# A transformer layer's finishing stage, with the next group's front among the present group's running sums

### Which function is being tuned?

```python
# x: (32, 64, 128) = 2048 tokens; o: the cross-attention's result per head
x_out = x + o @ li1_w + li1_b                                # proj, keep
h = gelu(_ln(x_out, ln3_g, ln3_b) @ li2_w + li2_b)           # norm 0, turn 0, hid
x = x0 + x3 + x_out + h @ li3_w + li3_b                      # mlp, added
xn = layernorm(x)                                            # norm 1, turn 1
Q, K, V = lin(xn, Wq, bq), lin(xn, Wk1, bk1), lin(xn, Wv, bv)        # qkvz
Wacc = cumsum(einsum('blhd,blhe->blhde', K, V), axis=1)      # sum 0 to 3
O1 = einsum('blhd,blhde->blhe', Q, Wacc)
E = xn[:, 1:] - O1[:, :-1]                                   # next
k2 = sigmoid(lin(xn[:, :-1], Wk2, bk2) / sqrt(128) * 0.02)
q2 = -leaky_relu(-Q[:, :-1] / sqrt(8), 0.02)                 # prev
WE = cumsum(einsum('blhd,blhe->blhde', k2, E), axis=1)       # sum 4 to 7
O2 = einsum('blhd,blhde->blhe', q2, WE)
x = x + lin(O1 + shifted(O2), Wp, bp)                        # y, turn 2, lin
h = layernorm(layernorm(x)) * ln_gamma + ln_beta             # norm 2, turn 3
probs = softmax(h @ router_w.T)                              # logits
out = x + silu(h @ q(shared_w1)) @ q(shared_w2).T \
        + top_prob * (silu(h @ q(expert_w1)[top]) @ q(expert_w2)[top].T)   # up, down
```

### What was edited?

The list of steps becomes a FRONT for group 0 and a BODY for each group x, in which a step belongs to group x (`this`, `halves`), to group x + 1 (`then`) or to group x - 1 (`up`, `down`, `logits`). The next group's projection, norm 0, feed-forward, norm 1 and QKVZ stand among the present group's sums and behind them. All nine downs stand in one body. The banks are shared out anew: the sums have two of their own, which up and down use as second banks only behind the sums; up 0 to 5 and down 0 to 2 have one bank each, except in the tail. Norm 2 and the transposes behind it get their own tiles and semaphores (`m0`, `mT`, `late_norms`). GpSimd's part of a norm is a step by itself (`power`). The matmuls and their shapes stay the same.

```diff
         nT = sb("nT", [P, GN])
-        hT = sb("hT", [P, GN])
-        hT_parts = sb("hT_parts", [P, 2, GN], F16)
+        mT = sb("mT", [P, GN])
+        hT = nT
+        hT_parts = sb("hT_parts", [P, 2, 2, GN], F16)
...
-        norms = Norms(nc, sb, var_ready, rstd_ready, 3, "f")
-        TURNS = 4
+        norms = Norms(nc, sb, var_ready, rstd_ready, 2, "f")
+        late_norms = Norms(nc, sb, late_var_ready, late_rstd_ready, 1, "g")
...
-        RING, SUMS, TURN = 4, 6, 7
+        UP, DOWN, RING, HALVES, SUMS, TURN = 0, 1, 2, 4, 6, 7
...
-        up = lambda *ns: [("up", n) for n in ns]
-        down = lambda e: [("down", e)]
-        several = lambda kind, *ns: [(kind, n) for n in range(*ns)]
-        halves = lambda *ns: [("sum", n, h) for n in range(*ns) for h in range(2)]
-        T1 = [("t1", q, q) for q in range(3)]
-        T2 = [("t2", q, q + 3) for q in range(5)]
-        OPENING = several("proj", GT) + [("keep",)] + T1 + T2
-        late = lambda e: [("late", e)]
-        BODY = [("moments", 0)] + late(6) + [("apply", 0)] + late(7) + [("turn", 0), ("logits",)] + several("hid", FT) + late(8) + [("mlp",)]
-        BODY += [("moments", 1)] + several("proj", GT) + [("apply", 1), ("keep",), ("turn", 1), ("next",)]
-        BODY += several("qkvz", GT) + up(0, 1) + [("prev",)] + up(2, 3)
-        BODY += halves(0, 1) + up(4, 5) + halves(1, 2) + up(6, 7) + halves(2, 3) + down(0) + halves(3, 4) + up(8, 9) + halves(4, 5) + down(1)
-        BODY += halves(5, 6) + up(10, 11) + halves(6, 7) + down(2) + halves(7, 8) + [("y",)] + up(12, 13) + [("turn", 2)]
-        BODY += down(3) + [("lin",), ("moments", 2)] + up(14, 15) + down(4) + [("apply", 2)] + up(16, 17)
-        BODY += [("turn", 3), ("low",)] + down(5)
-        TAIL = late(6) + late(7) + [("logits",)] + late(8) + up(0, 1, 2, 3)
+        up = lambda *ns: [("up", -1, n) for n in ns]
+        down = lambda e: [("down", -1, e)]
+        this = lambda kind, *arg: [(kind, 0) + arg]
+        then = lambda kind, *arg: [(kind, 1) + arg]
+        halves = lambda n: [("sum", 0, n, h) for h in range(2)]
+        T1 = [("t1", 0, q, q) for q in range(3)]
+        T2 = [("t2", 0, q, q + 3) for q in range(5)]
+        several = lambda kind, *ns: [(kind, 1, n) for n in ns]
+        FRONT = several("proj", *range(GT)) + then("keep") + T1 + T2 + then("moments", 0) + then("power", 0) + then("added") + then("apply", 0)
+        FRONT += then("turn", 0) + several("hid", *range(FT)) + then("mlp") + then("moments", 1) + then("power", 1) + then("apply", 1)
+        FRONT += then("turn", 1) + then("next") + several("qkvz", *range(GT))
+        BODY = this("prev") + [("logits", -1)] + halves(0) + then("proj", 0) + halves(1) + then("proj", 1) + up(0)
+        BODY += halves(2) + then("added") + then("proj", 2) + up(1) + halves(3) + then("proj", 3) + up(2)
+        BODY += halves(4) + then("keep") + then("moments", 0) + up(3) + down(0) + halves(5) + then("power", 0) + then("apply", 0) + up(4) + down(1) + up(5)
+        BODY += halves(6) + then("turn", 0) + several("hid", 0, 1) + halves(7) + several("hid", 2, 3) + this("y") + then("mlp")
+        BODY += up(6) + this("turn", 2) + down(2) + up(7) + this("lin") + then("moments", 1) + then("power", 1) + up(8) + down(3)
+        BODY += then("apply", 1) + this("moments", 2) + up(9) + then("turn", 1) + this("power", 2) + down(4) + up(10) + several("qkvz", 0, 1)
+        BODY += up(11) + down(5) + this("apply", 2) + several("qkvz", 2, 3) + up(12) + then("next") + this("turn", 3) + up(13) + down(6) + this("low")
+        BODY += up(14, 15) + down(7) + up(16, 17) + down(8)
+        TAIL = [("logits", -1)] + up(0, 1, 2, 3)
         TAIL += [s for e in range(NX) for s in down(e) + up(*range(2 * e + 4, min(2 * e + 6, 2 * NX)))]
         EXPERTS = ("up", "down", "logits")
-        AHEAD = ("proj", "keep")
         def program():
-            for step in OPENING:
-                yield step[0], 0, None, step[1:]
+            for kind, at, *arg in FRONT:
+                yield kind, 0, arg
             for x in range(GROUPS):
-                for kind, *arg in BODY:
-                    if kind == "late":
-                        if x >= 2:
-                            yield "down", None, x - 2, arg
-                    elif kind in AHEAD:
-                        if x < GROUPS - 1:
-                            yield kind, x + 1, None, arg
-                    elif kind not in EXPERTS or x:
-                        yield kind, x, x - 1, arg
-            for kind, *arg in TAIL:
-                if kind == "late":
-                    yield "down", None, GROUPS - 2, arg
-                else:
-                    yield kind, None, GROUPS - 1, arg
+                for kind, at, *arg in BODY:
+                    if 0 <= x + at < GROUPS:
+                        yield kind, x + at, arg
+            for kind, at, *arg in TAIL:
+                yield kind, GROUPS - 1, arg
+
+        def up_bank(y, n):
+            return UP if n % 2 or (n < 6 and y < GROUPS - 1) else HALVES + 1
+
+        def down_bank(y, e):
+            return HALVES if e % 2 and (e > 2 or y == GROUPS - 1) else DOWN
+
+        def turn_bank(done):
+            return (UP, DOWN, HALVES, HALVES + 1)[done % 4]
...
-                    if kind == "moments":
+                    if kind == "power" and arg[0] < 2:
                         norms.on_pool(pool, x, arg[0], w["minus_half"])
-                        if arg[0] == 0:
-                            pool.wait_ge(x0_in, x * 16 + 16)
-                            if x:
-                                pool.wait_ge(added_read, x)
-                            pool.tensor_tensor(added[:, :, :], x0[:, :, :], w["x3"][:, x * GT:x * GT + GT, :], ALU.add).then_inc(added_ready, 1)
+                    elif kind == "power":
+                        late_norms.on_pool(pool, x, 0, w["minus_half"])
+                    elif kind == "added":
+                        pool.wait_ge(x0_in, x * 16 + 16)
+                        pool.tensor_tensor(x0[:, :, :], x0[:, :, :], w["x3"][:, x * GT:x * GT + GT, :], ALU.add).then_inc(added_ready, 1)
                     elif kind == "sum" and arg[1] == 0:
...
-                            pe.wait_ge(norm_ready, x * TURNS + (n + 1))
+                            if n < 2:
+                                pe.wait_ge(norm_ready, x * 2 + (n + 1))
+                                if x:
+                                    pe.wait_ge(q2_ready, x)
+                                    pe.wait_ge(mT_ready, (x - 1) * 2 + n)
+                            else:
+                                pe.wait_ge(late_ready, x * 2 + (n - 1))
+                                if x < GROUPS - 1:
+                                    pe.wait_ge(nT_ready, x * 2 + n + 1)
                             for i in range(GT):
-                                last = nc.tensor.transpose(ps[:, TURN, P * i:P * i + P], n0[:, i, :], ident[:, :])
-                            last.then_inc(turned, 1)
+                                last = nc.tensor.transpose(ps[:, TURN, P * i:P * i + P], (n0 if n < 2 else m0)[:, i, :], ident[:, :])
+                            last.then_inc(turned if n < 2 else late_turned, 1)
...
                                 for f in range(FT):
-                                    last = nc.tensor.matmul(ps[:, SUMS, C * i:C * i + C], hid[:, f, P * i:P * i + P], w["li3"]["a2"][:, f, :],
+                                    last = nc.tensor.matmul(ps[:, RING, C * i:C * i + C], hid[:, f, P * i:P * i + P], w["li3"]["a2"][:, f, :],
                                                             start=(f == 0), stop=(f == FT - 1))
...
                                 pe.wait_ge(pairs_ready, x * 2 * GT + (n + 1))
                             if n >= 1:
                                 pe.wait_ge(sums_read, x * 4 * GT + (2 * n + half - 1))
+                            elif x >= 2:
+                                pe.wait_ge(acc_done, (x - 1) * NX + 2)
+                                pe.wait_ge(up_ready, (x - 1) * 2 * NX)
+                            else:
+                                pe.wait_ge(w_placed, 8)
                             tri = w["upto"] if n < GT else w["before"]
-                            nc.tensor.matmul(ps[:, RING + half, :], tri[:, :], pairs[:, n % 2, 512 * half:512 * half + 512],
+                            nc.tensor.matmul(ps[:, HALVES + half, :], tri[:, :], pairs[:, n % 2, 512 * half:512 * half + 512],
                                              start=True, stop=True).then_inc(half_summed, 1)
                         elif kind == "lin":
-                            pe.wait_ge(nT_ready, x * TURNS + 3)
+                            pe.wait_ge(mT_ready, x * 2 + 1)
+                            pe.wait_ge(err_ready, x * GT + GT)
                             for i in range(GT):
-                                last = nc.tensor.matmul(ps[:, SUMS, C * i:C * i + C], nT[:, P * i:P * i + P], w["wp"][:, :], start=True, stop=True)
```

(103 more changed lines are left out.)

23 lines of the change are left out of this document (11 added, 12 removed).

### What did one profiled run look like?

How to read it: one execution, slowest core, us unless ns; L and a number is a source line. 1 busy time by engine, 2 the same in 40 slices (tenths; PEclk the granted TensorE clock), 3 DMA queues, 4 the chain that set the end, 5 groups by cost and what they waited for, 6 DMA issues and landing times. The chain is left out here.

```text
span 1613.1 us, 26195 instructions
## 1 busy us (share of the span) xinstructions
PE 1432.4 (89%) x10361; PEld 694.8 (43%) x10361; DVE 1062.5 (66%) x2094; ACT 726.4 (45%) x872; POOL 562.7 (35%) x449
## 2 busy tenths in 40 slices
PE   4687776598999999999999999999999885989798
PEld 3455445233333333333333333333333452566557
DVE  8667878677866666566566576576565047577574
ACT  1445543244455555555555555545554321333334
POOL 5213216233564434434434335335342023314130
PEclk9989888699999999999999999999999897999999
DMA  7000000031021121022022021121120000000000
GB/s 127 1 1 1 0 0 22 29 79 44 25 54 36 33 54 46 23 55 51 18 55 50 25 55 44 29 51 44 29 50 8 21 8 7 1 1 14 7 1 14
DMA packets 75780, 48.84 MB, mean 30 GB/s; under 512 B 39432, under 2 KB 66704, under 8 KB 75664
## 3 DMA queue, kind: packets, MB, share of 16 engines
q1 hardware_dynamic: 73776, 47.23, 12.2%
q10 hardware_dynamic: 1888, 0.01, 0.1%
HBM read 30.04 MB, written 1.18 MB: 19 GB/s over the span
## 5 line engine op out<-in xcount | busy, mean ns | idle before, releaser
L1426 ACT ACTIVATE cross_expd<-banks 128x1024 f32<-128x1024 f32 x384 | 386.7, 1023 | 411.5 <-PE banks L1494 409.8
L1511 PE MATMUL banks<-cross_expd,keys 128*64 128x512 f32 (+1 forms) x1664 | 399.5, 603 | 6.8 <-ACT cross_expd L1426 1.0
L1494 PE MATMUL banks<-ahead_q,ahead_ctx_T 64*128 64x512 f16 x3072 | 388.2, 378 | 4.0 <-DMA ahead_q<-ahead_max_rows 2.0
L1106 DVE TENSOR_REDUCE ahead_part_max<-banks 128x1 f32<-128x512 f32 x256 | 175.7, 686 | 195.2 <-PE banks L1053 194.0
L1494 PEld LDWEIGHTS banks<-ahead_q,ahead_ctx_T 64*128 64x128 f16 x3072 | 152.7, 94 | 154.0 <-DMA ahead_q<-ahead_max_rows 27.5
L1511 PEld LDWEIGHTS banks<-cross_expd,keys 128*64 128x64 f32 (+1 forms) x1664 | 106.8, 136 | 184.7 <-issue 151.1
L1107 DVE TENSOR_REDUCE ahead_part_max<-banks 128x1 f32<-128x512 f32 x256 | 174.1, 680 | 0.0
L957 POOL TENSOR_TENSOR keys<-keys,context_mean 128x832 f32<-128x832 f32 x32 | 50.6, 1581 | 343.7 <-DVE context_mean L990 343.6
L1053 PE MATMUL banks<-ahead_ctx_T,ahead_q 64*128 64x512 f16 (+1 forms) x1024 | 151.6, 331 | 15.8 <-DVE ahead_part_max L1107 11.2
L966 POOL TENSOR_TENSOR context_rstd<-context_var,minus_half 128x13 f32<-128x13 f32 x32 | 77.7, 2427 | 171.9 <-DVE context_var L996 171.8
L1053 PEld LDWEIGHTS banks<-ahead_ctx_T,ahead_q 64*128 64x128 f16 x1024 | 42.6, 94 | 209.7 <-DVE ahead_part_max L1107 102.3
(11 more groups left out here) (255 smaller groups left out, 2011.4 us busy)
## 6 DMA issues: line engine op xcount, KB each, us to landing
ahead_q<-keys SPq DMA_DIRECT2D x120, 128.0 KB, 2.4
keys<-in_ctx SPq DMA_DIRECT2D x32, 384.0 KB
keys<-inverse_rows SPq DMA_DIRECT2D x64, 128.0 KB, 3.0
prep_x<-in_x SPq DMA_DIRECT2D x4, 256.0 KB, 4.3
li_a<-in_L_xattn_a_li_w SPq DMA_DIRECT2D x4, 256.0 KB, 4.2
ahead_q<-ahead_max_rows SPq DMA_DIRECT2D x64, 2.0 KB
attended<-in_L_ffn_expert_w SPq DMA_DIRECT2D x1, 1024.0 KB, 6.9
inverse_den<-attended SPq DMA_DIRECT2D x64, 2.0 KB, 2.0
```

The source lines that it names most:

```text
L1106: reduce(part_max[:, k, 0:1], bank, AX.X, ALU.max).then_inc(done, 1)
L1426: act.activation(expd[:, e:e + 2, 512 * (j % 2):512 * (j % 2) + 512], two, ACT.Exp, scale=SCORE_SCALE / QUERY_SCALE).then_inc(exp_done, 1)
L1494: last = nc.tensor.matmul(ps[:, SCORE + 2 * k + r, :], ctx_T[rows, slot_of(i), at:at + P], q[rows, slot_of(i), 512 * half:512 * half + 512 ...
L1511: last = nc.tensor.matmul(ps[CY * half:CY * half + CY, SUM, :], ctx_n[0:m, slot_of(i), j, :], expd[0:m, k, 512 * half:512 * half + 512], s ...
```

### How fast was the old version?

| | before |
|---|---|
| median of three runs | 1613.96 us |
| profiled execution's own time | 1614.86 us |
| its span in the trace | 1613.1 us |
| granted TensorE clock, mean of the span | 0.956 |
| busy: TensorE matmul / VectorE / ScalarE / GpSimd | 1432.4 / 1062.5 / 726.4 / 562.7 us |

### What was predicted before the run?

It took VectorE's work and the serial chain behind it to bound group 0's stretch, and TensorE's work plus waits the middle periods. Gains of 14 + 5 + 1 - 1 = 19 us gave 1595 us, range 1581 to 1608.

### Did it help?

The edit cost 1.2% of the run time.

The changed kernel takes 1634.82 us (median of four runs, 1629.67 to 1638.40) where the one before takes 1613.99 (1613.91 to 1615.49). The ratio is 1.0124, 95% interval 1.0091 to 1.0158. It is slower by about 20 us.

A forecast was written before the change was run, and what follows sets the result against it.

The forecast's parts named there:

- Group 0's sums with group 1's front among them: From the end of group 0's QKVZ to that of group 1's: 54 us instead of 68, a gain of 14 us.
- The middle periods: Two periods from logits to logits, 72.2 us before: 69 to 70 us each, a gain of 5 us for both.
- way to slower: VectorE and TensorE in lockstep over single banks: three periods with experts lose 7 us each, giving 1620 us; slower 0.09.
- The last group's sums and the experts' tail: End of the finish: stays as it is, less 1 us for the logits' wait ahead of the first expert.
- The opening: Start of the finish, group 0's front: gives only 1 us, since the removed projection had filled a norm's wait.

### Why was the prediction wrong?

**The measured outcome and its cause.** The change filled TensorE's idle stretch in group 0's sums and lost more in the three stretches with experts. The main cause is the order in which the new list puts the expert steps: in each of these stretches the last four down matmuls of a group stand right behind their own up matmuls, so that TensorE waits for ScalarE's Silu, 13.8 us in 13 waits; at the end of a stretch one down comes every 3.84 us where the tail shows 2.65. With only the ups behind the sums moved one step ahead, and nothing else touched, the kernel took 1614.56 us instead of 1634.82, and its ratio to the kernel before fell from 1.0124 to 0.9983. In the traces the three stretches with experts had become 28.9 us longer, and this edit took back 12.5 of them (most of the rest of the 20.3 us between the two medians is not assigned to a step), in spite of a lower granted clock in the middle stretches (0.93 and 0.93 against 1.00 and 0.96).

**Group 0's sums with group 1's front among them: right, a little optimistic.** From the end of group 0's QKVZ to that of group 1's the forecast was 54 us instead of 68. It took 56.4 (1329.90 to 1386.28), a gain of 11.6 us instead of 14. The forecast was 34 us up to the last sum and 18 to 20 behind it. The last sum's reduction ended after 39.2 us, as TensorE once waited 5.4 us for the pairs that GpSimd multiplies; the chain behind it took 17.2.

**The middle periods, "69 to 70 us each": a step that failed.** These are group 1's and group 2's stretches, and a gain of 5 us for both was forecast. They took 76.1 and 79.4, a loss of 11.0. The work per engine was about right (63 us of TensorE forecast, 63.9 and 67.2 busy in the trace); the waits were not. To the sum per engine a few us of slack was added, and no term stood for a step right behind the one it depends on through another engine. The Silu waits come to 4.3 us in each of these stretches. With the ups ahead and the logits a sum later (and a list of its own for the last group, much as before the change) these periods took 69.2 and 71.4 us. So the figure was about that of a well-ordered list, which this one was not. The single banks, which the prediction's way to slower names, stay in the middle periods of that kernel; what they cost there was not measured.

**"The last group's sums and the experts' tail stay as they are": the step that failed most.** A gain of 1 us was forecast there. The stretch went from 74.7 to 92.6 us, +17.9 of the +18.7 in all four. The last group has no next front, but it walks the same new list. Among its sums stand 6 ups and 2 downs where the old list had 10 and 3 and two more ups just ahead of them, and the other 12 ups and 7 downs come behind the sums, where five downs wait 5.2 us for the Silu. Moving the ups ahead took 7.5 us off it. Giving the last group nearly the old placement and two banks for ups and downs again took 8.1 us off; that also removes the Silu waits, so the two gains are largely the same. The remaining 9.8 us over before are not settled. Some 2 us of them are the logits and two ups, which the old list had done ahead of this stretch. The trace also shows two waits of 2.95 and 2.01 us, each followed by matmuls at half speed, and a granted clock of 0.93 over the stretch where it was 1.00 before.

**The start of the stretches.** The new list has the router's logits and ranks ahead of VectorE's first products of the sums, and TensorE waited 3.0 to 4.1 us there. One reason is that a rank multiply of 128x32 elements took 1.82 to 1.97 us beside a GpSimd operation of 1.95 to 1.97, and 0.19 alone. The Trainium skill, "SBUF — State Buffer", section "SBUF: two separate sides", says that a VectorE operation with two inputs in SBUF and a GpSimd operation that reads SBUF exclude one another for a whole instruction; the trace agrees: the two-input ranks ended with GpSimd's operations, and a reduction with one input took 0.19 us in between, beside one of them. With the logits one sum later the wait fell by 4.9 us in all, and the time moved by less than its uncertainty (ratio 1.0098 for 1.0124), so the share of this in the loss is not shown.

**The opening, "gives 1 us": it gave nothing.** The opening is group 0's front, from which the next group's projection was taken. From the first projection matmul to `prev`, the matmul behind QKVZ, it took 41.9 us before and 42.1 after. The projection that left norm 1's wait had kept TensorE busy for 7.1 us. In its place stand 4.74 us of idle time, and behind them TensorE came back at half speed, the lower of its two levels: the granted clock was 0.50 for the next 4.2 us, and 1.00 in the same place before. The chain of waits shows it (four transposes, `next`, QKVZ of group 0; QKVZ took 3.74 before):

```profile
1321.88 1.12 PE banks L1909 x4
1322.99 1.71 PE banks L1928 x2
1324.70 5.20 PE banks L1935 x8
```

The Trainium skill, "TensorE: Matmul & The Clock Gate", section "Part 1: The HAM clock gate", says that an idle TensorE falls to the lower of its two clock levels, 1.2 instead of 2.4 GHz, and comes back only after a time of work. In this place the trace agrees, with the 5.20 us for 3.74.

**The way to slower that was named** (7 us lost in each of three periods through lockstep over single banks, 1620 us) had the right places and in the main the wrong mechanism, and it was given 0.09. The losses were 3.4, 7.6 and 17.9, and most of what the experiments took back came from the order alone, with the single banks kept.

**What the interleaving is worth.** With the ups one step ahead, the logits one sum later and nearly the old placement and banks for the last group, the kernel took 0.9947 of the time before (0.9928 to 0.9967), 1608.39 us against 1616.43, or 8.0 us less. The idea holds; the order of the experts had to be kept along with it.

### What carries over to other kernels?

When a list of steps is dealt out anew, walk it once for pairs where a step of one engine stands right behind the step whose result it takes through another engine: each such pair costs a round trip (0.8 to 1.7 us of idle TensorE here), however free both engines are on average. Put the producer one step further ahead before trying anything else, and walk the last iteration by itself, since steps that had filled its gaps may not exist there. A filler taken out of a norm's wait can gain nothing where the wait stays: here 7.1 us of work left it, and the idle time and the lower clock behind it took the same time.

### What did the runs show of the hardware?

- A VectorE multiply of 128x32 elements with both inputs in SBUF took 1.97 us while GpSimd's 128x1024 multiply of 1.95 us ran, and 0.19 us when GpSimd was idle.
- TensorE came back slower from some waits in the finish: behind 4.14 and 2.95 us a sum of two halves took 2.55 and 3.38 us where 1.88 is usual. It did not do so each time: behind waits of 3.00, 3.02 and 3.00 us in the same place of the list it took 1.96, 2.49 and 3.75 us.
- The granted clock of one stretch with the same steps and the same waits was 1.00 in one trace and 0.94 in another (76.1 and 80.8 us). Stretches of single traces are compared only with the clock beside them.
